# Linear attention in an adaLN block: scores in 64-key tiles, and a new order of ScalarE's copies and TensorE's products

## What was changed

Scores: each head's 128 keys are handled in two halves of 64. Where a half's keys all come after a half of the queries, that half of the queries is left out. The stationary blocks are 64 x 64, in four places of the array. So that the short and the long blocks share the array evenly, half of the heads have their keys' halves swapped: the channels of q, k, v and proj are permuted at load, the k copy on ScalarE swaps the halves on its upper 64 partitions (one copy becomes two), GpSimd makes a further copy of half of hT, and the v product becomes two of 64 columns each. The mask gets a second plane for the swapped heads.

Order: ScalarE copies the sums ahead of the natural keys, and TensorE turns the sums ahead of q, k, v.

```diff
-            a.activation(qkT[:, par, 1, :], m_ps[:, P:2 * P], ACT.Identity, bias=kb_col[:, 0:1]).then_inc(s["qk_done"], 1)
+            a.activation(qkT[0:HALF, par, 1, :], m_ps[0:HALF, P:2 * P], ACT.Identity,
+                         bias=qkb_col[0:HALF, 1:2]).then_inc(s["qk_done"], 1)
+            a.activation(qkT[HALF:P, par, 1, :].rearrange("p (b t) -> p b t", b=2)[:, ::-1, :],
+                         m_ps[HALF:P, P:2 * P].rearrange("p (b t) -> p b t", b=2), ACT.Identity,
+                         bias=qkb_col[HALF:P, 1:2]).then_inc(s["qk_done"], 1)
...
+                if exists(0):
+                    act.wait_ge(s["o_ready"], n + 1)
+                    wait(act, s["oT_ready"], n - 1)
+                    a.activation(o_sb[par][:, :], o_ps[:, 0:2 * P], ACT.Copy).then_inc(s["o_copied"], 1)
                 if exists(1):
                     wait(act, s["f_ready"], n)
                     for h in range(2):
                         natural_keys(h)
                 if exists(0):
-                    act.wait_ge(s["o_ready"], n + 1)
-                    wait(act, s["oT_ready"], n - 1)
-                    a.activation(o_sb[par][:, :], o_ps[:, 0:2 * P], ACT.Copy).then_inc(s["o_copied"], 1)
                     act.wait_ge(s["state_turned"], n + 1)
...
                 if exists(2):
                     t, k = n + 2, (u + 2) % 4
-                    dve.wait_ge(s["qk_done"], 2 * t + 2)
+                    dve.wait_ge(s["qk_done"], 3 * t + 3)
...
+                def half_scores(G, k, keys, first_query):
+                    for h in range(2):
+                        rows, j, at = slice(FEAT * h, FEAT * h + FEAT), pair(G, k), P * k
+                        last = mm(ring[keys:keys + HALF, (base + 2 * G + h) % 4, at + first_query:at + P], kfT[rows, j, keys:keys + HALF],
+                                  qfT[u % 2][rows, j, first_query:P], start=True, stop=True, tile_position=(FEAT * h, keys))
+                        if k == 3 and first_query:
+                            last.then_inc(s["s_ready"], 1)
                 def scores(G):
-                    for j in range(4 * G, 4 * G + 4):
-                        for h in range(2):
-                            rows = slice(FEAT * h, FEAT * h + FEAT)
-                            last = mm(ring[:, (base + 2 * G + h) % 4, P * (j % 4):P * (j % 4) + P], kfT[rows, j, :],
-                                      qfT[u % 2][rows, j, :], start=True, stop=True, tile_position=(FEAT * h, 0))
...
+                    for k in range(2):
+                        half_scores(G, k, HALF, HALF)
+                        half_scores(G, k, 0, 0)
+                        half_scores(G, k + 2, HALF, 0)
+                        half_scores(G, k + 2, 0, HALF)
...
+                if exists(-1):
+                    pe.wait_ge(s["o_copied"], n)
+                    for k in range(2):
+                        last = tp(o_ps[:, (2 + k) * P:(3 + k) * P], o_sb[(u - 1) % 2][:, k * P:(k + 1) * P])
+                    last.then_inc(s["oT_ready"], 1)
                 if exists(2):
                     pe.wait_ge(s["hT_done"], n + 3)
...
-                    mm(m_ps[:, 2 * P:3 * P], hT[:, :], wqkv_sb[:, 2 * E:3 * E], start=True, stop=True).then_inc(s["qkv_ready"], 1)
+                    pe.wait_ge(s["hT_again"], n + 3)
+                    for half in range(2):
+                        last = mm(m_ps[:, 2 * P + HALF * half:2 * P + HALF * half + HALF], hT[:, HALF * half:HALF * half + P],
+                                  wqkv_sb[:, 2, half, :], start=True, stop=True)
+                    last.then_inc(s["qkv_ready"], 1)
...
-                if exists(-1):
-                    pe.wait_ge(s["o_copied"], n)
...
+                    pool.wait_ge(s["hT_done"], n + 4)
...
+                    g.tensor_copy(hT[:, P:P + HALF], hT[:, 0:HALF]).then_inc(s["hT_again"], 1)
```

More of the change, by code:

```diff
@@ L25 @@
 ROWS2 = 2 * HD
+HALF = P // 2
+BLOCK = E // 4
 SLOT_A, SLOT_W = (0, 1, 2, 0, 1, 0), (0, 0, 0, 1, 1, 2)
@@ L74, in adaln_block @@
         ident = sb("ident", [P, P])
-        causal = sb("causal", [P, P])
+        causal = sb("causal", [P, 2, P])
         earlier = sb("earlier", [P, P], BF16)
@@ L89, in adaln_block @@
         pad_rows = sb("pad_rows", [P, RW])
-        wqkv_sb = sb("wqkv_sb", [P, 3 * E])
-        qb_col = sb("qb_col", [P, 1])
-        kb_col = sb("kb_col", [P, 1])
+        wqkv_sb = sb("wqkv_sb", [P, 3, 2, HALF])
+        qkb_col = sb("qkb_col", [P, 2])
         vb_row = sb("vb_row", [P, E])
@@ L121, in adaln_block @@
         stats1, mv1, std1, xn1 = sb("stats1", [P, 6]), sb("mv1", [P, 2]), sb("std1", [P, 2]), sb("xn1", [P, 2, E])
-        hT = sb("hT", [P, P])
+        hT = sb("hT", [P, P + HALF])
         qkT = sb("qkT", [P, 2, 2, P])
@@ L184, in adaln_block @@
             "x_in0", "x_in1", "x_in2", "x_in3", "ln1_steps", "std1_done", "xT_ready", "hT_done", "qkv_ready",
-            "qk_done", "v_done", "s_ready", "s_masked", "q_ready", "q_done", "k_ready", "k_done",
+            "qk_done", "hT_again", "v_done", "s_ready", "s_masked", "q_ready", "q_done", "k_ready", "k_done",
             "kf_ready", "kf_done", "o_ready", "o_copied", "f_ready", "state_steps", "state_turned", "state_done", "oT_ready", "norm_steps",
@@ L196, in adaln_block @@
         stored = [s[f"out{k}"] for k in range(FUNROLL)]
-        IDENT_KNOWN, HEADS_KNOWN, POOL_CONSTS = 8, 10, 19
-        N_W = 9
+        IDENT_KNOWN, HEADS_KNOWN, POOL_CONSTS = 8, 10, 21
+        N_W = 15
         N_FFN_LOADS = 4 * EXPERTS
@@ L273, in _ @@
             load_x(0)
-            load(proj_nat[:, 0, :], proj.rearrange("h d m -> (h d) m"), "proj_in")
-            load(wqkv_sb[:, :], qkv_w, "weights_in")
+            for half in range(2):
+                for G in range(2):
+                    load(proj_nat[HALF * half + BLOCK * G:HALF * half + BLOCK * G + BLOCK, 0, :],
+                         proj.rearrange("h d m -> (h d) m")[HALF * G + BLOCK * half:HALF * G + BLOCK * half + BLOCK, :], "proj_in")
+            for half in range(2):
+                for G in range(2):
+                    load(wqkv_sb[:, :, half, BLOCK * G:BLOCK * G + BLOCK],
+                         qkv_w.rearrange("p (k G c r) -> p k G c r", k=3, G=2, c=2)[:, :, G, half, :], "weights_in")
             load(gw_nat[:, :], gate_w, "weights_in")
-            load(vb_row[:, :], qkv_b[2 * E:3 * E][None, :].to_broadcast([P, E]), "weights_in")
+            for half in range(2):
+                load(vb_row[:, HALF * half:HALF * half + HALF].rearrange("p (G r) -> p G r", G=2),
+                     qkv_b[2 * E:3 * E].rearrange("(G c r) -> c G r", G=2, c=2)[half][None, :, :].to_broadcast([P, 2, BLOCK]), "weights_in")
             with nc.allow_non_contiguous_dma(reason="bias columns"):
-                load(qb_col[:, :], qkv_b[0:E][:, None], "weights_in")
-                load(kb_col[:, :], qkv_b[E:2 * E][:, None], "weights_in")
+                for half in range(2):
+                    for G in range(2):
+                        at = HALF * G + BLOCK * half
+                        load(qkb_col[HALF * half + BLOCK * G:HALF * half + BLOCK * G + BLOCK, :],
+                             qkv_b[0:2 * E].rearrange("(k r) -> r k", k=2)[at:at + BLOCK, :], "weights_in")
             load_x(1)
@@ L374, in _ @@
             g.memset(head_of_row[:, :], 1.0).then_inc(s["pool_consts"], 1)
-            g.memset(causal[:, :], 1.0).then_inc(s["pool_consts"], 1)
+            g.memset(causal[:, :, :], 1.0).then_inc(s["pool_consts"], 1)
             g.memset(earlier[:, :], 1.0).then_inc(s["pool_consts"], 1)
@@ L388, in _ @@
                             base=HD, pattern=[[HD, HEADS]], channel_multiplier=-1).then_inc(s["pool_consts"], 1)
-            g.affine_select(out=causal[:, :], in_=causal[:, :], compare_op=ALU.is_ge, fill=0.0, base=0,
+            g.affine_select(out=causal[:, 0, :], in_=causal[:, 0, :], compare_op=ALU.is_ge, fill=0.0, base=0,
+                            pattern=[[1, P]], channel_multiplier=-1).then_inc(s["pool_consts"], 1)
+            g.affine_select(out=causal[:, 1, :], in_=causal[:, 1, :], compare_op=ALU.is_ge, fill=0.0, base=HALF,
                             pattern=[[1, P]], channel_multiplier=-1).then_inc(s["pool_consts"], 1)
@@ L402, in _ @@
             g.iota(iota_i[:, 128:128 + TILES], pattern=[[P, TILES]], base=0, channel_multiplier=1).then_inc(s["pool_consts"], 1)
+            pool.wait_ge(s["pool_consts"], POOL_CONSTS - 1)
+            g.affine_select(out=causal[0:HALF, 1, :], in_=causal[0:HALF, 1, :], compare_op=ALU.is_ge, fill=0.0, base=-HALF,
+                            pattern=[[1, P]], channel_multiplier=-1).then_inc(s["pool_consts"], 1)
             pool.wait_ge(s["dve_setup"], SETUP_DONE)
@@ L451, in step @@
                     g.tensor_copy(stage[k][:, COL_ID:COL_ID + 1], token_no[:, bass.ds(t, 1)]).then_inc(s["payload_done"], 1)
+                if exists(3):
+                    pool.wait_ge(s["hT_done"], n + 4)
+                    wait(pool, s["qkv_ready"], n + 3)
```

(65 more changed lines are left out.)

## What the kernel has to compute

```python
qkv = x @ qkv_w + qkv_b
...
q_prime = jax.nn.relu(jnp.einsum('bhld,hdm->bhlm', q, proj))
k_prime = jax.nn.relu(jnp.einsum('bhld,hdm->bhlm', k, proj))
kv_cumsum = jnp.cumsum(jnp.einsum('bhlm,bhld->bhlmd', k_prime, v), axis=2)
context = jnp.einsum('bhlm,bhlmd->bhld', q_prime, kv_cumsum)
norm = jnp.einsum('bhlm,bhlm->bhl', q_prime, jnp.cumsum(k_prime, axis=2))
out = context / (norm[..., None] + 1e-06)
```

## Baseline

| | before |
|---|---|
| time, median of 3 runs | 745.37 us (742.31 to 747.29) |
| profiled execution, its time and span | 745.27 us, 743.5 us |
| TensorE matmul (PE) busy | 681.5 us, 92% |
| TensorE weight load (PEld) busy | 595.4 us, 80% |
| VectorE (DVE) busy | 601.3 us, 81% |
| ScalarE (ACT) busy | 508.2 us, 68% |
| GpSimd (POOL) busy | 403.4 us, 54% |
| granted TensorE clock, mean | 0.967 |

### Profiler output for the unedited kernel

One profiled execution on the slowest core, in us unless ns is written; L12 is line 12 of the kernel. 1 busy time (PEld: TensorE's weight loads), 2 busy tenths in 40 slices (PEclk: granted clock), 3 DMA queues, 4 the chain that ended last, 5 costly groups with the idle time before them and its releaser, 6 DMA issues.

```text
span 743.5 us, 34059 instructions
## 1 busy us (share of the span) xinstructions
PE 681.5 (92%) x10144; PEld 595.4 (80%) x10144; DVE 601.3 (81%) x2346; ACT 508.2 (68%) x1380; POOL 403.4 (54%) x745
## 2 busy tenths in 40 slices
PE   3997989999999999999999999999996299999992
PEld 1376878888888888888888888888885199999992
DVE  7755668888988888888988888898886578888882
ACT  1274667877877787787777778777763177777771
POOL 2223445555546555555555555565553257777795
PEclk9998899999999999999999999999998599999996
DMA  2245643443444344344344334433430645555440
GB/s 75 67 105 159 175 105 99 111 115 97 108 112 102 100 115 109 97 110 117 96 109 115 97 102 118 103 100 109 112 98 25 193 118 146 136 139 140 133 130 14
DMA packets 118838, 81.99 MB, mean 110 GB/s; under 512 B 15887, under 2 KB 113441, under 8 KB 118800
## 3 DMA queue, kind: packets, MB, share of 16 engines
q1 hardware_dynamic: 111840, 63.20, 34.4%
q0 software_dynamic: 6528, 17.72, 6.5%
q10 hardware_dynamic: 432, 0.61, 0.3%
HBM read 49.87 MB, written 32.15 MB: 110 GB/s over the span
## 4 chain that ended last, share of the span: by engine, by line
PE 73%; DVE 9%; issue 7%; DMA 4%; SPq 3%; ACT 1%; POOL 1%; DVEq 0%; POOLq 0%; ACTq 0%
PE ring L1143 9%; PE ring L992 8%; PE ring L984 8%; PE o_ps L1009 7%; PE f_ps L949 5%; PE f_ps L1109 4%; PE o_ps L1153 4%; PE f_ps L1153 4%; PE ring L1081 4%; PE o_ps L1002 3%; DVE scoresT L648 3%; PE m_ps L949 3%; PE m_ps L1016 2%; PE m_ps L1091 2%; PE m_ps L1018 2%
## 5 line engine op out<-in xcount | busy, mean ns | idle before, releaser
L648 DVE TENSOR_TENSOR scoresT<-ring,causal 128x512 f32<-128x512 f32 x256 | 158.3, 680 | 1.9 <-PE ring L984 1.9
L984 PE MATMUL ring<-qfT,kfT 64*128 64x128 f32 x2048 | 132.4, 279 | 0.0
L984 PEld LDWEIGHTS ring<-qfT,kfT 64*128 64x128 f32 x2048 | 120.1, 189 | 10.7 <-issue 10.7
L455 POOL TENSOR_TENSOR h_tmp<-xn,mod_bc 128x128 f32<-128x128 f32 x64 | 28.8, 450 | 170.0 <-DVE xn L773 128.1
L992 PE MATMUL ring<-stack,proj_st 96*128 96x128 bf16 x1024 | 97.3, 224 | 12.0 <-DMA stack<-parts_dram 7.6
L992 PEld LDWEIGHTS ring<-stack,proj_st 96*128 96x128 bf16 x1024 | 67.6, 100 | 32.0 <-DVE scoresT L648 18.0
L515 ACT ACTIVATE qfT<-ring 128x512 f32<-128x512 f32 x128 | 75.9, 594 | 20.7 <-PE ring L992 20.6
L478 POOL DMA_INDIRECT out_x<-spare,res_i x72 | 72.1, 1002 | 22.6 <-issue 19.5
L1009 PE MATMUL o_ps<-scoresT,vaug 128*32 128x128 f32 x2048 | 81.0, 275 | 0.0
L412 POOL DMA_INDIRECT dispatch<-stage,slot_i x64 | 65.7, 1027 | 24.5 <-issue 20.0
L522 ACT ACTIVATE kfT<-ring 128x512 f32<-128x512 f32 x128 | 70.0, 609 | 1.8 <-PE ring L992 1.4
(11 more groups left out here) (200 smaller groups left out, 1826.9 us busy)
## 6 DMA issues: line engine op xcount, KB each, us to landing
parts_dram<-parts SPq DMA_DIRECT2D x192, 64.0 KB
stack<-parts_dram SPq DMA_DIRECT2D x64, 192.0 KB, 3.0
stack<-parts_dram SPq DMA_DIRECT2D x64, 128.0 KB, 3.1
xt<-dispatch SPq DMA_DIRECT2D x36, 200.0 KB, 2.4
qfT<-dispatch SPq DMA_DIRECT2D x36, 200.0 KB, 2.5
x_in<-in_L_attn_x SPq DMA_DIRECT2D x64, 64.0 KB, 2.4
stack<-parts_dram SPq DMA_DIRECT2D x64, 64.0 KB, 3.2
w_sb<-in_L_ffn_w SPq DMA_DIRECT2D x16, 256.0 KB
```

Source lines behind the costliest of these rows:

```text
L648: v.tensor_tensor(scoresT[:, 4 * k:4 * k + 4, :], ring[:, (base + k) % 4, :].rearrange("p (j t) -> p j t", j=4), causal[:, None, :].to_bro ...
L984: last = mm(ring[:, (base + 2 * G + h) % 4, P * (j % 4):P * (j % 4) + P], kfT[rows, j, :], qfT[u % 2][rows, j, :], start=True, stop=True, ...
```

## Forecast, written ahead of the run

The prediction took a loop from the sums over ScalarE's copies, v's eviction, masks and key features as the bound: 8.35 us against 8.0, +22 us over 64 steps, a little off for overlap, giving 761 us, range 728 to 780.

## Timing with the edit

Run time went up by 4.5%.

The changed kernel takes 779.13 us (median of four runs, 775.07 to 780.18) against 744.41 us: 1.0454 times the time of the kernel before, with a 95% interval of 1.04 to 1.0507. It is 35 us slower. Between 100 and 500 us the granted TensorE clock is 1.00 in both profiles, so the clock is not the reason.

A forecast was written before the change was run, and what follows sets the result against it.

The forecast's parts named there:

- Direction and loop: Token step: loop over ScalarE's copies, v's eviction and masks lengthens from 8.0 to 8.35 us; slower by over 1%, chance 0.58.
- TensorE follows itself almost everywhere: Token steps before the change: TensorE waits on almost nothing but itself, so a step is about 8.0 us.
- ScalarE's moved copies: Natural keys on ScalarE, now between the sums and q, k: two copies, put at 1.02 us in the new loop.
- Turned sums ahead of q, k, v let normalization start earlier, but that isn't last in this loop: TensorE's new order in each step: normalization can start earlier, but doesn't end last; no time entered for it.
- The sum: New loop from the end of the sums, added up: 8.35 us against 8.0, times 64 steps +22 us.
- overlap: Taken off the +22 us of the longer steps: only "a little", no size given in the prediction.
- the other terms: Loop: sums' copy 0.34, natural keys 1.02, state 0.45, v 0.25, masks 2.47, hand-overs 0.15, TensorE's closing stretch 2.5 us.

## Looking back

### Why the prediction was right on the direction and wrong on the size

The main cause: each step is a loop from the sums over ScalarE's copies, v's eviction, four masks, features and sums back to the sums. The shorter scores don't lie on the part that sets its time, while the third copy and the work that the two moves put ahead of q and k lie on it. From the start of the sums' copy to v's eviction a step takes 2.82 us instead of 2.33; from there to the next copy 5.72 us instead of 5.73, with scores of 1.57 us or of 2.06. What fills the first part in the changed kernel is, on TensorE, the wait for the copied sums, their transposes and a v product of twice the instructions, or, just as long, the natural keys and the state on ScalarE; and behind both stand the three copies of q and k.

**Direction and loop: right.** The prediction said that TensorE would not collect its saving of about 0.35 us a step, since a loop over ScalarE, v's eviction and the masks would be longer. TensorE's share did fall about so (scores 0.49 us less, v 0.41 us in place of 0.22), and the loop did set the step. Its starting point, that TensorE follows itself almost everywhere, held for half of the steps only: in the kernel before the chain runs through the scores in two steps of four, and in the other two through VectorE's normalization and masks already. Taking the third copy out of the changed kernel (k evicted by one copy in place of two) brought it from 779.1 to 758.7 us, and 0.38 us off the first part of the loop.

**"ScalarE's moved copies": a true path, but one of two.** The prediction laid the longer loop to the natural keys, now between the sums and q, k, and to nothing on TensorE. With the natural keys moved back alone the kernel took 777.6 us, and with TensorE's order put back alone 777.8: no gain beyond the spread of the runs from either. With both put back it took 758.6. ScalarE's path and TensorE's end within 0.02 us of each other in the step that was followed.

**"Turned sums ahead of q, k, v let normalization start earlier, but that isn't last in this loop": a delay put at nothing.** It is true of normalization, but the same move puts ScalarE's copy of the sums (0.39 us) and the transposes (0.44 us) ahead of q, k and v on TensorE. That is the second half of the tie. It adds no time on top of ScalarE's path, so it is not why the forecast was too small; it is why putting ScalarE's order back alone cures nothing.

**The sum: the step that failed, a loop that was sized too small.** The prediction made the loop 8.35 us against 8.0, so +22 us over 64 steps, and then took some 6 us off for overlap, to 761 us. In one step of the changed kernel, followed along the chain, the same terms come to 8.49 us. The three copies of q and k took 1.04 us and not 0.9, and the last key features 0.40 and not 0.27; the other terms together were 0.13 us less than put down. Three steps in four last just these 8.49 us, so there was no overlap to take off, and the fourth is longer still. The mean step measured 8.54 us against 8.06, so 0.48 us and not 0.35 was lost, 29.7 us over all steps. The range went up to 780 us and took in the 779.1 only at its edge; the forecast itself held 16 of the 35 us.

**The setup: left out of the sum.** Loading the permuted weights takes nine more loads, and they are issued one after the other, so that the load of the expert bias behind them is issued at 12.06 us instead of 6.70. The chain of the changed kernel's first microseconds (start us, us, what) shows each at 0.4 to 0.7 us of SyncE's time:

```profile
4.02 0.69 SPq L267
...
4.75 0.61 SPq L267
```

The first v eviction starts 3.4 us later, at 23.2 us. With the tiles kept and both old orders put back it starts at 23.1 us too, and with the two orders alone, without the tiles, at 20.2.

**Why less work on TensorE bought nothing.** The kernel before was near a balance, with two steps of four set by TensorE and two by VectorE's normalization and masks. TensorE was busy 394.9 of 400 us between 100 and 500 us, but in the steps that it set the masks, four of 2.47 us in all, ran just behind it, and a bank of scores is free for the features only when it is masked. VectorE's program has the masks behind v's eviction, so scores that are ready earlier wait there: TensorE was busy 371.8 of 400 us afterwards. The Trainium skill, in "Perfetto Trace Analysis", section "Identifying the Most-Contended Engine", says that matmul busy time is not a good measure of how close TensorE is to its roofline, since pipelined instructions look smaller in the trace. No run here measures that distance. What the trace shows is that 99% busy time went with a step whose second half kept its 5.7 us when 0.49 us of scores was taken out.

### What to carry to other kernels

Before you shorten the engine that looks full, cut the step at two or three events and see which part of the loop the shortened work lies on: here 5.72 us stayed 5.72. When two reorderings are made at once, undo each alone and both together; two waits that end at the same time hide each other, and undoing one gives back nothing. Count what an enabling layout costs on the engines behind it: one more copy of half the partitions on ScalarE cost 20 us in the order that was chosen, and a quarter of the score columns left out gave nothing.

### What the runs showed of the hardware

A copy of 64 partitions took about as long here as one of 128. These are the three copies of q and k in the changed kernel, by line on ScalarE between 200 and 500 us:

```profile
L554 ACT ACTIVATE qkT<-m_ps,qkb_col 128x128 f32<-128x128 f32 x35 | 12.9, 368 | 2.1
L558 ACT ACTIVATE qkT<-m_ps,qkb_col 64x128 f32<-64x128 f32 x35 | 12.7, 362 | 0.9
L555 ACT ACTIVATE qkT<-m_ps,qkb_col 64x128 f32<-64x128 f32 x35 | 12.2, 350 | 0.0
```

Splitting the k copy by partitions so doubled its cost. The Trainium skill, in "ScalarE: Activation LUTs", section "What ACT_TABLE_LOAD costs", gives an activation of a 128-partition tile with a bias column about 280 ns plus 0.833 ns for each element of a partition, which would be an estimated 387 ns for 128 elements; the trace agrees within 5% for the copy of 128 partitions, 368 ns.

The v product in two halves of 64 columns took 0.41 us for four instructions, and 0.22 us for two with 128 columns: about 0.1 us each, with half the columns or all. Each of these instructions has its own weight load of 128 columns (192 ns mean in both traces, between 200 and 500 us).
